# Selective scan: all 16 states within a chunk of nodes, state sum in PSUM, input product on GpSimd

## The edit

The loop order is turned: for each chunk of 625 nodes all 16 states are gone through, and a small tile `carry` keeps each state's last value for the next chunk. The input product moves from VectorE to GpSimd, which reads the B row from SBUF; ScalarE copies that row there from PSUM and also writes `carry`. The sum over states is made by TensorE: float32 products with the identity matrix, two pieces for each half of the channels, that add up in PSUM over the 16 states of a chunk; VectorE then adds the sum to y and multiplies by z chunk by chunk. GpSimd's addition is gone. All selecting rows are built once, and the loops are unrolled by the program. Below, long runs of removed lines are cut: they stand in the kernel above.

```diff
 def selective_scan(k, y, z, parts, dt, u, a_log):
     nc = k.nc
     SN, CH, NC = STATES, 625, 5
-    CUT = [(0, 512), (512, CH - 512)]
...
+    CUT = [(0, 512), (512, CH)]
+    STEPS = NC * SN
+    with stage(k) as s:
+        al, A = s.sb("al", [128, 2, SN]), s.sb("A", [128, 2, SN])
+        sel, mask = s.sb("sel", [DT_ROW, SN, 2, 128], BF16), s.sb("mask", [DT_ROW, BC])
+        dA, dB, hh, pr = (s.sb(n, [128, 2, 2, CH]) for n in ("dA", "dB", "hh", "pr"))
+        row_b, carry = s.sb("row_b", [128, 2, CH]), s.sb("carry", [128, SN, 2])
+        ps_b, ps_c, ps_y = s.ps("ps_b", [128, 1024]), s.ps("ps_c", [128, 1024]), s.ps("ps_y", [128, 2, 1024])
+        loaded, chain, raised, sels, exps, copied, carried, made, scanned, prods, b_mm, c_mm, y_mm, y_read = (
+            s.sem(n) for n in ("loaded", "chain", "raised", "sels", "exps", "copied", "carried", "made", "scanned", "prods", "b_mm", "c_mm", "y_mm", "y_read"))
+        part = lambda n: slice((n // SN) * CH, (n // SN) * CH + CH)
+        both = lambda row: row.unsqueeze(1).to_broadcast([128, 2, CH])
         with s.block() as block:
             @block.sync
             def _(sp):
@@ -1815,90 +1814,110 @@
             @block.gpsimd
             def _(pool):
-                pool.sem_inc(adds, 2)
...
+                for n in range(STEPS):
+                    pool.wait_ge(copied, n + 1)
+                    if n >= 2:
+                        pool.wait_ge(scanned, n - 1)
+                    nc.gpsimd.tensor_tensor(dB[:, n % 2, :, :], both(row_b[:, n % 2, :]), u[:, :, part(n)], ALU.mult).then_inc(made, 1)
             @block.tensor
             def _(pe):
-                pe.sem_inc(bcs, 2)
...
+                def spread(ps, n, v):
+                    for lo, hi in CUT:
+                        ins = nc.tensor.matmul(ps[:, lo:hi], sel[:, n % SN, v, :], parts[:, (n // SN) * CH + lo:(n // SN) * CH + hi], start=True, stop=True)
+                    return ins
+                pe.wait_ge(sels, 1)
+                spread(ps_b, 0, 0).then_inc(b_mm, 1)
+                spread(ps_c, 0, 1).then_inc(c_mm, 1)
+                for n in range(STEPS):
+                    st, c = n % SN, n // SN
+                    if n + 1 < STEPS:
+                        pe.wait_ge(copied, n + 1)
+                        spread(ps_b, n + 1, 0).then_inc(b_mm, 1)
+                    pe.wait_ge(prods, n + 1)
+                    if n + 1 < STEPS:
+                        spread(ps_c, n + 1, 1).then_inc(c_mm, 1)
+                    if st == 0 and c:
+                        pe.wait_ge(y_read, c)
+                    for h in range(2):
+                        for lo, hi in CUT:
+                            ins = nc.tensor.matmul(ps_y[:, h, lo:hi], k.ident[:], pr[:, n % 2, h, lo:hi], start=st == 0, stop=st == SN - 1)
+                    ins.then_inc(y_mm, 1)
             @block.scalar
             def _(act):
+                def decays(n):
+                    if n >= 2:
+                        act.wait_ge(scanned, n - 1)
+                    for h in range(2):
+                        ins = nc.scalar.activation(dA[:, n % 2, h, :], dt[:, h, part(n)], ACT.Exp, scale=A[:, h, n % SN:n % SN + 1])
+                    ins.then_inc(exps, 1)
+                def row(n):
+                    act.wait_ge(b_mm, n + 1)
+                    if n >= 2:
+                        act.wait_ge(made, n - 1)
+                    nc.scalar.activation(row_b[:, n % 2, :], ps_b[:, 0:CH], ACT.Copy).then_inc(copied, 1)
                 act.wait_ge(loaded, 16)
-                nc.scalar.activation(A[:, :, 0:SN], al[:], ACT.Exp).then_inc(exps, 1)
...
+                nc.scalar.activation(A[:], al[:], ACT.Exp).then_inc(raised, 1)
+                act.wait_ge(sels, 1)
+                row(0)
+                decays(0)
+                for n in range(STEPS):
+                    if n + 1 < STEPS:
+                        row(n + 1)
+                        decays(n + 1)
+                    act.wait_ge(scanned, n + 1)
+                    nc.scalar.activation(carry[:, n % SN, :], hh[:, n % 2, :, CH - 1], ACT.Copy).then_inc(carried, 1)
             @block.vector
             def _(dve):
                 c_ = Chain(dve, chain)
-                dve.wait_ge(exps, 1)
...
+                dve.wait_ge(raised, 1)
+                c_.step(nc.vector.tensor_scalar(A[:], A[:], -1.0, None, ALU.mult))
+                c_.link(nc.vector.tensor_tensor(mask[:], k.ident[0:DT_ROW, 0:BC], k.ident[0:DT_ROW, BC:2 * BC], ALU.add))
+                c_.link(nc.vector.tensor_tensor(mask[:], mask[:], k.ident[0:DT_ROW, 2 * BC:3 * BC], ALU.add))
+                for v in range(2):
+                    c_.step(nc.vector.tensor_copy(sel[:, :, v, :], mask[:, v * SN:(v + 1) * SN].unsqueeze(2).to_broadcast([DT_ROW, SN, 128])))
+                c_.wait()
+                dve.sem_inc(sels, 1)
+                def scan(n):
+                    st, c = n % SN, n // SN
+                    dve.wait_ge(exps, n + 1)
+                    dve.wait_ge(made, n + 1)
+                    if n >= 2:
+                        dve.wait_ge(carried, n - 1)
+                    for h in range(2):
+                        ins = nc.vector.tensor_tensor_scan(hh[:, n % 2, h, :], dA[:, n % 2, h, :], dB[:, n % 2, h, :], carry[:, st, h:h + 1] if c else 0.0, ALU.mult, ALU.add)
+                    ins.then_inc(scanned, 1)
+                def product(n):
+                    dve.wait_ge(c_mm, n + 1)
+                    if n >= 2:
+                        dve.wait_ge(y_mm, n - 1)
+                    dve.wait_ge(scanned, n + 1)
+                    nc.vector.tensor_tensor(pr[:, n % 2, :, :], both(ps_c[:, 0:CH]), hh[:, n % 2, :, :], ALU.mult).then_inc(prods, 1)
+                def finish(c):
+                    dve.wait_ge(y_mm, SN * (c + 1))
+                    ycut, zcut = y[:, :, c * CH:(c + 1) * CH], z[:, :, c * CH:(c + 1) * CH]
+                    nc.vector.tensor_tensor(ycut, ycut, ps_y[:, :, 0:CH], ALU.add).then_inc(y_read, 1)
+                    dve.wait_ge(y_read, c + 1)
+                    nc.vector.tensor_tensor(zcut, ycut, zcut, ALU.mult)
+                scan(0)
+                for n in range(STEPS):
+                    if n + 1 < STEPS:
+                        scan(n + 1)
+                    if n % SN == 0 and n:
+                        finish(n // SN - 1)
+                    product(n)
+                finish(NC - 1)
```

More of the change, by code:

```diff
@@ L1840, in _ @@
             @block.scalar
             def _(act):
-                act.wait_ge(loaded, 16)
-                nc.scalar.activation(A[:, :, 0:SN], al[:], ACT.Exp).then_inc(exps, 1)
[L1844 to L1851, removed]
+                def decays(n):
[4 more added lines that the diff above has]
+                    ins.then_inc(exps, 1)
```

## The computation

```python
dA = jnp.exp(dt[:, :, None] * A)                  # 3125 x 256 x 16
dBx = (dt * xc)[:, :, None] * Bm[:, None, :]      # dt * xc is the kernel's u
def step(h, t):
    dA_t, dBx_t, C_t = t
    h = dA_t * h + dBx_t
    return (h, h @ C_t)                           # sum over the 16 states
_, y = lax.scan(step, jnp.zeros((xc.shape[1], D_STATE), xs.dtype), (dA, dBx, Cm))
y = y + xc * D_param
y = y * jax.nn.silu(z)
```

## The kernel as it stood

| what | us |
|---|---|
| median of 3 runs | 7985.13 (7983.47 to 7994.99) |
| the profiled execution | 7969.36 |
| its span in the trace | 7967.7 |
| scan stage, load of A_log (3409.79) to the end of y times z (4022.87) | 613.1 |
| first B, C rows (3413.22) to the end of the last addition (4016.17) | 603.0, 7.54 a step |
| 3600 to 3800: VectorE busy | 193.4 of 200 |
| 3600 to 3800: GpSimd busy | 103.0 of 200 |
| 3600 to 3800: ScalarE busy | 39.6 of 200 |
| 3600 to 3800: TensorE busy, granted clock | 33.1 of 200, 0.50 |

### Profiler output for the unedited kernel

The page is one execution under the profiler, slowest core; times in us unless marked ns, Lnnn a source line. Parts: engine busy times, 40 slices in busy tenths (PEclk is TensorE's granted clock), DMA queues, the critical chain, the costliest instruction groups (busy, mean ns, idle before and its releaser), DMA issues. The chain is left out here.

```text
span 7967.7 us, 67261 instructions
## 1 busy us (share of the span) xinstructions
PE 4466.5 (56%) x16661; PEld 3233.0 (41%) x16661; DVE 3877.7 (49%) x7877; ACT 2058.2 (26%) x4299; POOL 3341.2 (42%) x2886
## 2 busy tenths in 40 slices
PE   6799566178158720311127576976882955665163
PEld 3466344157146610100015343755662743334152
DVE  3344566211366645699934686236663024543111
ACT  4688000012123310412222112222330214544010
POOL 0777777211357711045520363006772015772313
PEclk8899777589566755655558798986665976666596
DMA  5233433255245521000020121004552634662253
GB/s 152 94 115 114 97 100 94 75 171 181 63 111 143 143 65 40 3 0 0 0 67 10 32 46 33 12 19 127 144 144 57 191 104 144 189 189 48 72 160 107
DMA packets 562857, 728.99 MB, mean 91 GB/s; under 512 B 194010, under 2 KB 421433, under 8 KB 559360
## 3 DMA queue, kind: packets, MB, share of 16 engines
q1 hardware_dynamic: 394530, 382.68, 16.6%
q0 software_dynamic: 168080, 343.54, 15.8%
HBM read 554.94 MB, written 174.38 MB: 92 GB/s over the span
## 5 line engine op out<-in xcount | busy, mean ns | idle before, releaser
L600 PE MATMUL ps<-msg,same 128*125 128x256 f32 (+2 forms) x3328 | 1379.1, 579 | 727.4 <-DMA msg<-rel_rows,src_rel 246.0
L600 PEld LDWEIGHTS ps<-msg,same 128*125 128x125 f32 x3328 | 864.9, 280 | 1079.7 <-DVE msg L694 309.5
L576 POOL DMA_INDIRECT msg<-d_gat,src_i x832 | 923.3, 1110 | 265.9 <-issue 237.9
L576 POOL DMA_INDIRECT msg<-d_lin,src_i x416 | 451.9, 1086 | 241.4 <-issue 124.3
L576 POOL DMA_INDIRECT msg<-rel_rows,src_rel x416 | 422.3, 1015 | 141.0 <-issue 117.9
L490 POOL DMA_INDIRECT rec<-rec,slot_i x391 | 422.1, 1080 | 119.1 <-issue 100.6
L1165 POOL DMA_DIRECT2D answered<-y x90 | 102.8, 1143 | 849.6 <-DVE y L1152 806.4
L1824 POOL TENSOR_TENSOR xc<-xc,dA 128x1250 f32<-128x1250 f32 x80 | 307.8, 3848 | 346.7 <-DVE dA L1892 346.7
L1837 PE MATMUL ps<-parts,sel 96*128 96x512 bf16 x320 | 97.9, 461 | 610.8 <-DVE dA L1892 489.1
L1127 ACT ACTIVATE hid<-ps_h,b 128x250 f32<-128x250 f32 x380 | 178.2, 469 | 950.8 <-PE ps_h L1092 950.8
L1092 PE MATMUL ps_h<-xT,w 128*128 128x250 f32 x1520 | 357.0, 390 | 94.2 <-DMA b<-in_L_ffn_b 48.5
(11 more groups left out here) (551 smaller groups left out, 9135.1 us busy)
## 6 DMA issues: line engine op xcount, KB each, us to landing
lo_rows<-lo_r SPq DMA_DIRECT2D x208, 256.0 KB, 3.5
fil<-rec SPq DMA_DIRECT2D x104, 512.0 KB, 3.8
w<-in_L_ffn_w SPq DMA_DIRECT2D x80, 512.0 KB
w<-in_L_ffn_w SPq DMA_DIRECT2D x40, 1024.0 KB
rows<-sent SPq DMA_DIRECT2D x93, 250.0 KB
answered<-y POOLq DMA_DIRECT2D x90, 250.0 KB
rel_rows<-row SPq DMA_DIRECT2D x25, 896.0 KB
lo_rows<-ffn_lo_r SPq DMA_DIRECT2D x64, 250.0 KB
```

The source lines that it names most:

```text
L576: nc.gpsimd.indirect_dma_start(msg[:, g % R, j, :], None, table, bass.IndirectOffsetOnAxis(idx[:, n:n + 1], 0)).then_inc(msg_in[g % R], 16)
L600: nc.tensor.matmul(ps[:, j, 0:width], same[:, g % 2, j, :], msg[:, g % R, j, 0:width], start=True, stop=True).then_inc(mm, 1)
```

## Forecast, written ahead of the run

A ring of waits bounds the scan stage: C product 1.44, TensorE 4.8, row copy 0.75, GpSimd 2.40, scans 2.92, handoffs 0.3, 12.6 us a step. That is 1,008 us against 603, adding about 395: 8,380 us, between 8,270 and 8,450.

## Measured

The kernel now needs 5.6% more time.

The changed kernel takes 8435.74 us (median of 8 runs, 8406.01 to 8444.71); the kernel before, in runs beside it, 7984.33 us (8 runs). The ratio is 1.0561, with a 95% interval of 1.0548 to 1.0574: slower by 451 us.

A forecast was written before the change was run, and what follows sets the result against it.

The forecast's parts named there:

- a ring over five links: Scan stage: C product, TensorE, row copy, GpSimd product and scans follow one another without overlap, 12.6 us a step with handoffs.
- the float32 sum on TensorE is too dear in itself: Rival posed with the follow-up runs: TensorE's float32 sum is too dear wherever it stands; no chance given.
- the product on GpSimd is the cost: Rival posed with the follow-up runs: GpSimd's product and VectorE's waiting for it are the main cost; no chance given.
- the row copy: ScalarE's copy of the B row in each scan step, put at about 0.75 us.
- the strongest way to the other side: TensorE's B spread not held by the sum, GpSimd works ahead: 5.4 us a step, about 7,815 us; chance of faster 0.04.
- TensorE was put at 4.8 us: TensorE's spreads and identity products per step, mostly at the lower clock; the lower clock alone gives 5.4 us.
- GpSimd's product was put at 2.40 us: GpSimd's input product in each scan step, put at 2.40 us, as its addition took before.
- the chunk ends: Chunk sums and y times z in parts, put at about the cost of the single product at the end.
- the 2.92 us of scans: VectorE's pair of scans in each step, put at 2.92 us.
- the 1.44 us product: VectorE's C product in each scan step, made behind the next step's scan, put at 1.44 us.
- the 8 us of idling before each burst on TensorE: TensorE idles some 8 us before each burst, so mostly the lower clock was assumed.
- the rest of the program: Everything behind the scan stage, said to gain nothing.

## Looking back

### Why the prediction was right, and where it was off

The prediction was 8,380 us, with a range of 8,270 to 8,450; the kernel took 8435.74 us. The mechanism it named is the one that the runs show. The size was 56 us short, near the upper end of the range.

- **The main cause: the order of the waits closes a ring over five links, and it is 13.2 us long.** A ring is a chain of waits that leads from an instruction back to the same instruction of the next step, so that a step cannot be shorter than the chain. Scan n+2 needs its input product from GpSimd; that needs the B row that ScalarE copies; that needs TensorE's B spread; that stands in TensorE's program behind the identity products of step n; and those wait for VectorE's C product, made behind scan n+1. The prediction read this off the code. In the trace of the changed kernel one step is 2.85 (scans) + 1.49 (C product) + 5.62 (TensorE) + 0.77 (row copy) + 2.49 (GpSimd) = 13.22 us with no overlap, against 7.54 us a step before. With the B spread put one step earlier on TensorE (and one wait added on VectorE), and all the work kept, the kernel took 7996.75 us: it was 18 us above the kernel before, where the changed one was 451 us above it.
- **Rival: the float32 sum on TensorE is too dear in itself.** Refuted as the whole cause; it is 4.36 us of the ring's 13.22. With the identity products of 15 of 16 states left out the kernel took 8124.48 us, still above the 7979 us of before; the ring without them is 9.07 us. With the B spread early, leaving them out saved 121 us, and in the changed kernel 311 us.
- **Rival: the product on GpSimd is the cost.** With it back on VectorE, and the row copy gone, the kernel took 8222.78 us: 213 us less, but 244 us above before. Two links of 0.77 and 2.49 us became one of 1.55 us, and TensorE was busy 47 us less over the stage, since more of its bursts came to the higher clock: 56 of the 70 that the timeline lists whole, against 21 of 78 in the changed kernel.
- **Busy time misleads here.** By busy time a step could have fallen from 7.54 us to scans plus one GpSimd product, 5.4 us; the prediction gave that as the strongest way to the other side, at 7,815 us, if GpSimd could work ahead. Even with the spread moved the kernel did not get there: a step took 7.6 us. The ring over two steps was still what bound it (14.95 us in the pair of steps read), and in about every second step the scans on it stood for GpSimd (5.45 us for a pair, not 2.93). That price can be read in the trace of the kernel before, where the pair took 2.81 us at the least and 5.44 us beside an addition on GpSimd.
- **What was mis-sized: two terms of the ring, which was put at 12.6 us and measured at 13.2.** TensorE was put at 4.8 us, mostly at its lower clock and perhaps at the higher one at a burst's end. It was busy 424.4 us over 80 steps, 5.3 us each, so this term is short by 0.5 us a step, 40 us in all: a step at the lower clock alone took 5.62 us, and in 57 of the 78 bursts of identity products that the timeline lists whole the higher clock came too late. GpSimd's product was put at 2.40 us, the shortest addition of before, and took 2.63 us on average, 18 us in all. The other links were a little shorter than put (row copy 0.69 us against 0.75, scans 2.85 from start to start against 2.92), so the ring is 0.6 us longer than put, 47 us over 80 steps.
- **What was lost in the adding up.** 80 steps of 12.6 us are 1,008 us, 405 more than 603, but the prediction went on with 395 and gave no reason. It put the chunk ends at about what the one product at the end had cost, 6.7 us; they are five pairs of VectorE operations of 1.44 and 1.46 us, 14.5 us in all, 8 more. With the 47 us of the ring the three come to 65 us, where the scan stage grew by 457 us and not by 395.
- **What held:** the row copy (0.75 us put, 0.69 us measured), the 2.92 us of scans (2.93), the 1.44 us product (1.43), the 8 us of idling before each burst on TensorE (7.6 to 7.8, though the rows after which the products were priced stood behind 28.1 us of idling), and the rest of the program, put as unchanged (7354.6 and 7360.2 us).

### What to carry to other kernels

When work moves between engines, write down for one step which instruction waits for which, with the place of each instruction in its own engine's program, and follow it back to the same instruction of the next step: the sum of that ring is the step, whatever the busy shares say. An instruction that feeds the far end of the pipeline must stand in its engine's program ahead of the one that waits for the near end. Moving the B spread here was worth 439 us. Look also at what a ring protects: by the order of the code this one had kept a scan from overwriting states that were still to be read, so the kernel with the early spread has one wait more (no kernel was run without it). And a ring that is made to cover two steps lets engines run side by side that took turns before, which has its own price: here the scans took 91 us more.

### What the runs showed of the hardware that was not expected

The higher clock mostly came too late to be used. The windows of the changed kernel over one burst and the idle time behind it (length, then busy us of TensorE's products, its weight loads, VectorE, ScalarE and GpSimd, then the granted clock) show it:

```profile
3844.00:3846.00 2.00, 2.00 (x4) 0.97 (x5) 0.00 (x0) 0.00 (x0) 0.00 (x0) 0.50 0.00 0
3846.00:3848.00 2.00, 2.00 (x5) 1.10 (x4) 0.00 (x0) 0.00 (x0) 0.00 (x0) 0.50 0.00 0
3848.00:3849.60 1.60, 1.55 (x5) 0.51 (x3) 0.00 (x0) 0.02 (x1) 0.00 (x0) 0.50 0.00 0
3850.00:3853.00 3.00, 0.00 (x0) 0.00 (x0) 0.16 (x1) 1.78 (x4) 2.40 (x1) 1.00 0.00 0
3854.00:3858.00 4.00, 0.00 (x0) 0.00 (x0) 3.97 (x4) 0.00 (x0) 0.00 (x0) 0.50 0.00 0
```

The whole burst ran at 0.50, 1.2 GHz; 2.4 GHz was granted while TensorE ran nothing, and was gone before the next burst at 3860. Of the 78 bursts of identity products that the timeline lists whole, 57 took 4.56 or 4.57 us, as this one did. In the other 21 the higher clock came inside the burst and they took 3.60 to 4.44 us, like this one of 3.60 us, which began at 3925.88 behind the same 7.83 us of idling:

```profile
3925.30:3928.00 2.70, 2.62 (x6) 1.32 (x7) 0.02 (x1) 0.00 (x0) 0.00 (x0) 0.50 0.00 0
3928.00:3929.00 1.00, 1.00 (x4) 0.63 (x4) 0.00 (x0) 0.00 (x0) 0.00 (x0) 0.82 0.00 0
3929.00:3929.80 0.80, 0.75 (x5) 0.31 (x3) 0.00 (x0) 0.01 (x1) 0.00 (x0) 1.00 0.00 0
```

Why some bursts got it and most did not was not tried. From 3800 to 4000 the granted clock averages 0.62, so the mean over a stretch says little of the clock that the products ran at. The Trainium skill, page "TensorE: Matmul & The Clock Gate", section "What's actually happening", says that the throttled clock is the default and that activity releases it; the trace agrees, with 0.50 granted at the start of both bursts and 1.00 behind or at the end of them, and adds that what a burst of 5.6 us releases can fall into the idle time behind it.

The scans stood for GpSimd's product as a whole: with the B spread early a pair took 5.45 us, about 2.93 and the 2.5 us of one product. It can also be GpSimd that stands. In the kernel before one addition, begun just ahead of a pair of scans, took 5.29 us in place of 2.40, and the pair (3655.28) its 2.92 us; a VectorE product with one operand in PSUM took 1.43 us beside that same addition:

```profile
3655.10 5.29 POOL L1824 TENSOR_TENSOR xc<-xc,dA 128x1250 f32<-128x1250 f32 x1 [4.11 <-DVE dA L1892]
...
3655.28 2.92 DVE L1887 TENSOR_TENSOR_SCAN hh<-dA,hh,dB 128x625 f32<-128x625 f32 x2
...
3658.12 1.43 DVE L1876 TENSOR_TENSOR dB<-ps,u 128x1250 f32<-128x1250 f32 x1
```

The Trainium skill, page "SBUF — State Buffer", section "Who interferes with whom", says that the ports which VectorE and GpSimd share are held exclusively, that a VectorE instruction with two inputs in SBUF contends for them with a GpSimd instruction that reads SBUF, and that one with at most one SBUF input, outside the two-port modes, does not; the numbers here agree.

GpSimd's product took between 2.39 and 2.83 us in the changed kernel with no scan beside it; why it is not always 2.40 us was not tried.
